# Windowed-attention scores with the token on the partition, the norm of q applied behind them

### What does this kernel compute?

```python
q, k, v = split(shift_tokens(x) @ Wqkv)          # 16 heads of 64
q = l2norm(q) * q_scale;  k = l2norm(k) * k_scale
q = q * cos * scale + rotate_half(q) * sin * scale
k = k * cos * inv + rotate_half(k) * sin * inv
# windows of 32 tokens; the keys of a window are its own 32 and the 32 before
sim = einsum('bhwie,bhwje->bhwij', bq, bk2) * 8.0
attn = softmax(where(mask, -big, sim))
x = x + einsum('bhwij,bhwje->bhwie', attn, bv2) @ Wo
x = x + ffn(shift_tokens(x))                     # layernorm, W1, gelu gate, W2
```

### What does the change do?

Each score block is now one head and one window: 64 head dimensions by 32 tokens of q (at the row half of that head and the column group of that window) against 64 keys. A bank then holds the 8 even or the 8 odd heads, with the token on the partition, and its 32 matmuls replace 16 of double the width. Since a partition is now a token, the inverse norm of q is applied to the shifted scores (two GpSimd multiplies, between the shift and the exponential) and no longer to q before it is turned. q is kept as plain copies, one by VectorE and one by ScalarE, where both copied halves of both chunks. The heads are done as 8 matmuls of 256 columns where there were 4 of 512, with the two row halves in turn; for that x is needed at both row halves, which a DMA inside SBUF provides in place of a second copy by VectorE. The layout of the mask, of the head order and of the places in each engine's order follow. The norm's tile is doubled.

```diff
@@ -90,9 +90,9 @@
         LNG = sb('LNG', [E, DEPTH])
         LNB = sb('LNB', [E, DEPTH])
         B1 = sb('B1', [P, DEPTH, 2 * len(FFC)])
-        BAND = sb('BAND', [P, 2, P])
+        BAND = sb('BAND', [P, 2, 2 * WIN])
         PAST = sb('PAST', [P, 1])
-        bandb = sb('bandb', [P, 2, 4, P], BF16)
+        bandb = sb('bandb', [P, 2, PAIRS, 2 * WIN], BF16)
         SQF = sb('SQF', [E, P])
         VEF = sb('VEF', [E, P])
         RSF = sb('RSF', [E, P])
@@ -119,6 +119,12 @@
             sp.dma_start(WVT[:, :, :], wvt[l]).then_inc(s_vo_in.sem, 16)
             sp.dma_start(WO[:, :, :], wo[l].rearrange('(c p) e -> p c e', p=P)).then_inc(s_vo_in.sem, 16)
+        def swap_x(sp, g):
+
+            sp.wait_ge(s_xkept.sem, s_xkept.at(g))
+            for up in range(2):
+                sp.dma_start(XK[g % 2][rows(up), 2:4, :], XK[g % 2][rows(1 - up), 0:2, :]).then_inc(s_xswapped[g % 2].sem, 16)
+
         def newton(dve, guess, v, done, unit, step):
             if step == 0:
@@ -135,11 +141,11 @@
         T2 = [sb(f'T2{i}', [P, 512]) for i in range(2)]
         SQ = [sb(f'SQ{i}', [P, 512]) for i in range(4)]
         SS = sb('SS', [P, 2 * HEADS])
-        RN = sb('RN', [P, 2 * HEADS])
+        RN = [sb(f'RN{i}', [P, 2 * HEADS]) for i in range(2)]
         RW = sb('RW', [P, 2 * HEADS])
         KL0 = sb('KL0', [P, PAIRS, FRAME])
-        QZ = sb('QZ', [P, PAIRS, 4, 2 * WIN])
-        XK = [sb(f'XK{i}', [P, 2, E]) for i in range(2)]
+        QL = sb('QL', [P, PAIRS, P])
+        XK = [sb(f'XK{i}', [P, 4, E]) for i in range(2)]
         WU0 = sb('WU0', [E, HEADS, E])
         B1L = [sb(f'B1L{i}', [P, 2 * len(FFC)]) for i in range(2)]
         GE = [sb(f'GE{c}', [P, P]) for c in range(len(FFC))]
@@ -230,10 +236,11 @@
         s_guess = sig('s_guess', 4)
         s_rnorm = sig('s_rnorm', 4)
         s_rot = sig('s_rot', 4)
-        s_scaled = sig('s_scaled', 4)
+        s_scaled = sig('s_scaled', 2)
+        s_qscaled = sig('s_qscaled', 2)
         s_qkturned = sig('s_qkturned', 4)
         s_kkept = sig('s_kkept', 2)
-        s_qkept = [sig(f's_qkept{e}', 2) for e in range(2)]
+        s_qkept = [sig(f's_qkept{a}') for a in range(2)]
         s_scores = sig('s_scores', 2)
         s_max = sig('s_max', 2)
         s_shift = sig('s_shift', 2)
...
@@ -321,15 +329,10 @@
             return range(skip(t) // WIN, P // WIN)
-        IN_TURN = (0, 2, 1, 3)
-
-        def turns(g):
-
-            return [i for i, w in enumerate(IN_TURN) if w in windows(g % TILES)] if here(g) else []
-
-        def turns_done(g, i):
-
-            return i + 1 if i == turns(g)[0] else 1
+        def head_of(j):
+
+            r, b = divmod(j, PAIRS)
+            return 4 * (b % 4) + 2 * r + b // 4
         def vo_bank(l, q):
...
@@ -408,12 +414,19 @@
                     t2 = T2[c % 2][:, :].rearrange('p (h a d) -> p h a d', a=2, d=HALF)
                     pool.tensor_tensor(t1, t1, t2[:, :, ::-1, :], ALU.add).then_inc(s_rot.sem, 1)
-                def scale(g, c):
+                def scale_k(g, c):
                     pool.wait_ge(s_rot.sem, s_rot.at(g, c))
                     pool.wait_ge(s_rnorm.sem, s_rnorm.at(2 * g + c // 2))
                     t1 = by_head(T1[:, c, :])
-                    r = RN[:, 8 * c:8 * c + 8].rearrange('p (h j) -> p h j', j=1).to_broadcast([P, 8, DH])
+                    r = RN[g % 2][:, 8 * c:8 * c + 8].rearrange('p (h j) -> p h j', j=1).to_broadcast([P, 8, DH])
                     pool.tensor_tensor(t1, t1, r, ALU.mult).then_inc(s_scaled.sem, 1)
+
+                def scale_q(g, e):
+                    pool.wait_ge(s_shift.sem, s_shift.at(g, e))
+                    pool.wait_ge(s_rnorm.sem, s_rnorm.at(2 * g + 1))
+                    v = by_head(PL[:, e, :])
+                    r = RN[g % 2][:, HEADS + e:2 * HEADS:2].rearrange('p (h j) -> p h j', j=1).to_broadcast([P, 8, DH])
+                    pool.tensor_tensor(v, v, r, ALU.mult).then_inc(s_qscaled.sem, 1)
                 def clamp(g, kind):
                     h = slice(HEADS * kind, HEADS * kind + HEADS)
@@ -423,15 +436,15 @@
                 def inverse_norms(g, kind):
                     h = slice(HEADS * kind, HEADS * kind + HEADS)
-                    u = 2 * g + kind
+                    u, rn = 2 * g + kind, RN[g % 2][:, h]
                     pool.wait_ge(s_guess.sem, s_guess.at(g, 2 * kind + 1))
-                    pool.tensor_tensor(RW[:, h], RN[:, h], SS[:, h], ALU.mult).then_inc(s_rnorm.sem, 1)
+                    pool.tensor_tensor(RW[:, h], rn, SS[:, h], ALU.mult).then_inc(s_rnorm.sem, 1)
                     pool.wait_ge(s_rnorm.sem, s_rnorm.at(u, 0))
-                    pool.tensor_tensor(RW[:, h], RW[:, h], RN[:, h], ALU.mult).then_inc(s_rnorm.sem, 1)
+                    pool.tensor_tensor(RW[:, h], RW[:, h], rn, ALU.mult).then_inc(s_rnorm.sem, 1)
                     pool.wait_ge(s_rnorm.sem, s_rnorm.at(u, 1))
                     pool.tensor_scalar(RW[:, h], RW[:, h], -0.5, 1.5, ALU.mult, ALU.add).then_inc(s_rnorm.sem, 1)
                     pool.wait_ge(s_rnorm.sem, s_rnorm.at(u, 2))
-                    pool.tensor_tensor(RN[:, h], RW[:, h], RN[:, h], ALU.mult).then_inc(s_rnorm.sem, 1)
+                    pool.tensor_tensor(rn, RW[:, h], rn, ALU.mult).then_inc(s_rnorm.sem, 1)
                 def normalise(g, a):
                     pool.wait_ge(s_recip.sem, s_recip.at(g, a))
...
@@ -494,14 +506,12 @@
                         clamp(k, 0)
                         rotate(k, 1)
                         inverse_norms(k, 0)
-                        scale(k, 0)
-                        scale(k, 1)
+                        scale_k(k, 0)
+                        scale_k(k, 1)
+                        rotate(k, 2)
                         clamp(k, 1)
-                        rotate(k, 2)
+                        rotate(k, 3)
                         inverse_norms(k, 1)
-                        scale(k, 2)
-                        rotate(k, 3)
-                        scale(k, 3)
                     if here(k) and k % TILES == 1 and k // TILES + 1 < DEPTH:
                         fold_scales(k // TILES + 1)
@@ -625,19 +635,25 @@
                     elif c < 2:
                         read = (s_gelu, s_gated)[c]
                         pe.wait_ge(read.sem, read.at(g - 3))
-                        pe.wait_ge(s_xkept[c].sem, s_xkept[c].at(g - 1))
+                        if c == 0:
+                            pe.wait_ge(s_xkept.sem, s_xkept.at(g - 1))
                     else:
                         pe.wait_ge(s_shift.sem, s_shift.at(g - 1, c - 2))
                     pe.matmul(FRONT[c][:, :], ZA[:, cols(t)], WQK[l % 2][:, c // 2, c % 2 * 512:c % 2 * 512 + 512], start=True, stop=True).then_inc(s_front.sem, 1)
-                def turn_x(g, back):
-
-                    pe.wait_ge(s_prod.sem, s_prod.at(g, back))
-                    c0 = PAD + g % TILES * P - back * WIN
-                    pe.transpose(UP[back][:, SPARE], ZA[:, c0:c0 + P], ident[:, :]).then_inc(s_xturned.sem, 1)
+                def turn_x(g):
+
+                    pe.wait_ge(s_prod.sem, s_prod.at(g, 0))
+                    for w in range(2):
+                        c0 = PAD + g % TILES * P + (w - 1) * WIN
+                        m = pe.transpose(UP[0][:, CHUNK[2 + w]], ZA[:, c0:c0 + P], ident[:, :])
+                    m.then_inc(s_xturned.sem, 1)
                 def turn_qk(g, c):
-                    pe.wait_ge(s_scaled.sem, s_scaled.at(g, c))
+                    if c < 2:
+                        pe.wait_ge(s_scaled.sem, s_scaled.at(g, c))
+                    else:
+                        pe.wait_ge(s_rot.sem, s_rot.at(g, c))
                     if g == 0:
                         pe.wait_ge(d_res.sem, d_res.at(STEPS - 1 if c == 2 else 0))
@@ -651,26 +667,26 @@
                         m = pe.transpose(QK_TURN[c][:, i * P:(i + 1) * P], T1[:, c, i * P:(i + 1) * P], ident[:, :])
                     m.then_inc(s_qkturned.sem, 1)
-                def scores(g, a):
+                def scores(g, e):
                     l, t = divmod(g, TILES)
-                    if a == 0:
+                    if e == 0:
                         pe.wait_ge(s_const.sem, 11)
                         pe.wait_ge(s_kkept.sem, s_kkept.at(g))
-                    for kept in s_qkept:
-                        pe.wait_ge(kept.sem, kept.at(g, a))
-
-                    pe.wait_ge(s_prod.sem, s_prod.at(g, 2 + a))
+
+                    pe.wait_ge(s_prod.sem, s_prod.at(g, 2 + e))
                     kl, kp = vo_parts(g)
                     if kp:
-                        pe.wait_ge(s_vokept.sem, s_vokept.at(kl, kp[a]))
+                        pe.wait_ge(s_vokept.sem, s_vokept.at(kl, kp[e]))
                     pe.wait_ge(s_b1l.sem, s_b1l.at(l))
-                    pe.matmul(SCORE[a][:, :], identb[:, :], bandb[:, 1 if t == 0 else 0, :, :].rearrange('p c n -> p (c n)'), start=True, stop=False, skip_group_check=True)
-                    for pr in range(4 * a, 4 * a + 4):
```

(155 more changed lines are left out.)

### What does the profiler show before the change?

One profiled execution on the slowest core, in us unless ns is written; L12 is line 12 of the kernel. 1 busy time (PEld: TensorE's weight loads), 2 busy tenths in 40 slices (PEclk: granted clock), 3 DMA queues, 4 the chain that ended last, 5 costly groups with the idle time before them and its releaser, 6 DMA issues.

```text
span 556.4 us, 11511 instructions; the slowest of 8 cores (551.5 to 556.4 us)
## 1 busy us (share of the span) xinstructions
PE 512.2 (92%) x4015; PEld 364.8 (66%) x4015; DVE 389.2 (70%) x880; ACT 316.5 (57%) x688; POOL 291.2 (52%) x438
## 2 busy tenths in 40 slices
PE   8699999999779999999999999999999999989886
PEld 5356765766557667667676676676766766767566
DVE  3344556658577788687787887887877878768734
ACT  2444655454444666657656666565575665655653
POOL 2421433225485574864846846657448566383510
PEclk9889999999898999999999999999999999899999
DMA  8940000020000200032001120030200300000000
GB/s 225 223 150 2 2 1 2 11 67 2 0 1 1 68 11 1 1 114 77 1 2 48 67 78 2 0 110 6 77 2 1 114 3 0 2 1 1 5 1 10
DMA packets 15291, 20.72 MB, mean 37 GB/s; under 512 B 1408, under 2 KB 11908, under 8 KB 14468
## 3 DMA queue, kind: packets, MB, share of 16 engines
q1 hardware_dynamic: 15236, 20.00, 12.0%
HBM read 19.82 MB, written 0.18 MB: 36 GB/s over the span
## 4 chain that ended last, share of the span: by engine, by line
PE 33%; POOL 27%; DVE 20%; issue 11%; ACT 3%; SPq 2%; DMA 1%; DVEq 0%; POOLq 0%
POOL T L416 10%; POOL T L409 10%; DVE NML L1120 4%; PE bank L566 4%; PE bank L673 4%; DVE RSL L1128 4%; DVE T L1097 4%; PE bank L651 3%; PE bank L758 3%; PE bank L718 3%; PE bank L575 3%; ACT PR L922 3%; PE bank L590 2%; DVE SS L1104 2%; DVE T L1096 2%
## 5 line engine op out<-in xcount | busy, mean ns | idle before, releaser
L409 POOL TENSOR_TENSOR T<-T 128x512 f32<-128x512 f32 x72 | 91.9, 1276 | 22.4 <-DVE T L1097 20.9
L440 POOL TENSOR_TENSOR PL<-PL,RIL 128x512 f32<-128x512 f32 x36 | 37.5, 1043 | 115.4 <-DVE RIL L1131 115.4
L416 POOL TENSOR_TENSOR T<-T,RN 128x512 f32<-128x512 f32 x72 | 74.9, 1052 | 6.5
L701 PEld LDWEIGHTS bank<-YS,WU 128*128 128x128 f32 x576 | 69.6, 192 | 7.7 <-issue 7.7
L701 PE MATMUL bank<-YS,WU 128*128 128x128 f32 (+1 forms) x576 | 72.2, 274 | 0.0
L651 PE MATMUL bank<-ident,T 128*128 128x128 f32 x288 | 45.7, 289 | 26.0 <-POOL T L416 18.7
L468 POOL TENSOR_SCALAR PR<-PR,RI 128x512 f32<-128x512 f32 x48 | 32.6, 692 | 66.5 <-DVE RI L1212 66.3
L631 PE MATMUL bank<-WQK,ZA 128*128 128x512 f32 x144 | 66.7, 605 | 0.0
L651 PEld LDWEIGHTS bank<-ident,T 128*128 128x128 f32 x288 | 31.3, 144 | 46.9 <-POOL T L416 25.2
L692 PE MATMUL bank<-PT,XK 64*128 64x512 f32 x132 | 59.6, 641 | 0.0
L922 ACT ACTIVATE PR<-PR,NM 128x512 f32<-128x512 f32 x48 | 34.3, 715 | 43.3 <-DVE NM L1237 43.3
(11 more groups left out here) (117 smaller groups left out, 962.9 us busy)
## 6 DMA issues: line engine op xcount, KB each, us to landing
WQK<-wqk_dram SPq DMA_DIRECT2D x6, 1024.0 KB, 6.7
WVT<-wvt_dram SPq DMA_DIRECT2D x6, 512.0 KB, 5.1
WO<-wo_dram SPq DMA_DIRECT2D x6, 512.0 KB, 6.5
W1S<-w_dram SPq DMA_DIRECT2D x6, 341.0 KB, 7.5
MASK<-mask_dram SPq DMA_DIRECT2D x3, 256.0 KB, 10.7
W2S<-w_dram SPq DMA_DIRECT2D x6, 114.0 KB
WR<-attn_Wr_dram SPq DMA_DIRECT2D x1, 512.0 KB, 11.8
W<-attn_Wk_dram SPq DMA_DIRECT2D x1, 384.0 KB, 5.9
```

The costliest lines, as they stand in the source:

```text
L409: pool.tensor_tensor(t1, t1, t2[:, :, ::-1, :], ALU.add).then_inc(s_rot.sem, 1)
L416: pool.tensor_tensor(t1, t1, r, ALU.mult).then_inc(s_scaled.sem, 1)
L701: m = pe.matmul(MISC[:, part(t, Y)], WU[l % 2][:, h, :], YS[:, h, part(t)], start=h == 0, stop=h == HEADS - 1)
```

### What were the times without the change?

| | before |
|---|---|
| time, median of 3 | 560.81 us |
| the profiled execution, its own time | 558.66 us |
| its span, slowest core (all cores 551.5 to 556.4) | 556.4 us |
| granted TensorE clock, cores | 0.978 to 0.991 |
| busy: TensorE / its weight loads | 512.2 us (92%) / 364.8 us (66%) |
| busy: VectorE / ScalarE / GpSimd | 389.2 (70%) / 316.5 (57%) / 291.2 us (52%) |
| chain that ended last | TensorE 33%, GpSimd 27%, VectorE 20%, issue 11%, ScalarE 3% |

### Did it help?

Run time went up by 8.1%.

The changed kernel took 606.27 us (median of four runs, 599.19 to 607.67) against 560.04 us: a ratio of 1.081, 95% interval 1.071 to 1.091. It is slower by 46 us.

A forecast was written before the change was run, and what follows sets the result against it. The prediction took a ring through several engines, no engine alone, to bound a 22 us slot: about 1.0 us added, about 1.2 us removed, -0.2 us times 17 slots, about -3 us, giving 557.5 us, range 543 to 572.

The forecast's parts named there:

- this reorder: GpSimd's order: rotating the last chunk moves up by a Newton step and a multiply; part of about 1.2 us removed a slot.
- The multiply ahead of the exponential: Between shift and exponential: the 1.05 us q multiply moves there, so the sum of rows comes 0.5 us later.
- The narrow score passes: TensorE's score banks: twice the passes cost 1.1 us more at 35 ns each, or nothing if overlapped; 0.5 us taken.
- The strongest way to the other side: Score banks: narrow passes cost the full 35 ns, both banks come late; some +0.7 us a slot, 572 us; slower overall 0.37.
- The paired heads: TensorE's head passes: all heads of opposite row halves now paired, freeing about 1 us, part of it ahead of XNF.
- The limit by the feed-forward input: Feed-forward products, which need XNF: at most 1.1 us comes free in the slot before that chain binds.
- the score term: Score banks with twice the passes: 0.5 us added a slot, the middle between 1.1 us and nothing.

### Why was the prediction wrong?

The prediction was 557.5 us, slightly faster, with a range of 543 to 572; the kernel took 606.27 us, where it had taken 560.04 us. The step that failed is one left out of the sum: the change also reorders GpSimd's and ScalarE's programs, and the prediction priced only what that frees.

**The main cause.** In GpSimd's order the change puts the clamp of q's squared norms behind the rotation of q's first chunk, 1.27 us later than before. The prediction read this reorder as a gain, since q's chunks are then turned earlier, and did not follow the clamp to its reader. Its reader is ScalarE's guess of the inverse norm, and behind that guess in ScalarE's order stand the copies of two head banks, for which TensorE waits. Summed over the layer part, ScalarE's wait for the clamps of k and q grew from 45.7 to 60.1 us (for q's alone from 26 to 43) and TensorE's wait for head copies from 7.2 to 32.2 us. With the clamp exchanged with that one rotation, and all else as changed, the kernel took 551.85 us with a granted clock of 0.983. With the clamp left late and ScalarE's guess moved behind the head copies it took 543.22 us. So neither the new scores, nor the heads, nor the DMA are the loss; the order is.

**Most of the loss is the clock.** The idle stretches (1.17, 2.24 and 1.84 us in three slots in a row) cost more than themselves: behind 14 of the 17 of the layer part the granted clock fell to 0.50, from 0.5 to 2.1 us after TensorE was at work again, and twelve feed-forward passes took 2.76 us. The clock stayed there for about 3 us in nine of them, 7 us in one, but 17 us in four, with the score banks (1.93 us instead of 1.10) and the projections in that time: 106 us in all at the lower level, where the kernel before had 10. With idle matmuls in these stretches, and the late clamp kept, the feed-forward passes took 1.47 us, the clock was 0.992 to 0.995 and the kernel took 563.57 us. So about 43 us of the loss are half-speed work (45 against the 608.4 us that the changed kernel took on the same chip). The remaining 12 us, down to the 551.85 us with the earlier clamp, are the late copies and what the idle matmuls themselves take, not separated. The prediction had no term for the clock; it took durations at full speed. The two levels are those that the Trainium skill names ("TensorE: Matmul & The Clock Gate", What's actually happening), 1.2 and 2.4 GHz; the trace agrees, with a granted clock of 1.00 ahead of the fall and 0.50 behind it.

**The multiply ahead of the exponential: right.** The forecast was 0.5 us a slot, since half of it hides behind the second shift. From the first shift's start to its sum the trace has 2.01 us before and 2.51 us after, at full clock (about 3.0 us in the slots where the scores run at the lower clock and the second shift itself comes late). How much of the 0.5 us reaches the slot's length no run shows.

**The narrow score passes: mis-sized.** The forecast took half of the 1.1 us that a bank would cost if a pass of half the width still took 35 ns. A bank of 64 passes took 1.10 us, 17 ns each, against 1.11 us for 32: nothing is lost at full clock. With three windows the bank takes the same time, 48 passes in 1.09 us now and 24 in 1.15 before: in each case the fullest column group has 16 passes, about 69 ns each, and the other groups run beside it. The strongest way to the other side, which rested on 35 ns, did not happen, and the kernel was slower for another reason. The Trainium skill ("TensorEngine Tiling (Array Packing)", Instruction Overhead) has about 60 cycles for each matmul, which at 2.4 GHz is an estimated 25 ns. Paid one after the other that would make 1.6 us of 64 passes; the bank took 1.10, so here it is not paid in turn across the column groups, and the measurement decides.

**The paired heads: right.** Two banks of heads now take 1.14 us together in every slot; before, a pair took 1.13 us and a single bank 1.12. All head passes of the layer part went from 59.6 to 38.3 us, 1.2 us a slot where the forecast was about 1. That tiles of different row halves run in parallel is what the Trainium skill states ("TensorEngine Tiling (Array Packing)", Key Properties), and the trace agrees. The DMA that brings x to the other half lands in 2.0 us with a slot's time to do so, and nothing in the trace waits for it.

**The limit by the feed-forward input: right, as far as it went.** The forecast let at most 1.1 us a slot come free before the chain to the feed-forward input binds. TensorE's waits for the q multiplies, 15.3 us in all, are gone, and with the clamp one place forward it waits 7.3 us for the feed-forward input instead of 0.8. The new scheme with the clamp ahead of the rotation is 551.85 against 559.1 us on the same chip (one execution; 560.04 us on the first chip), about 7 us faster where the forecast was 3. Without the score term, 0.5 us in 17 slots and not paid, the forecast would have been about 12 us faster, so its nearness here is in part luck.

**What stays open.** The late clamp alone in the old kernel cost 81 us (640.5 us), more than in the new (46 us over the old kernel, 54 to 56 us over the new one with the earlier clamp). The old kernel's TensorE then also waited 17.6 us for the feed-forward input; how much of the 81 us goes that way was not tried; up to some 70 of them can be the clock, by the estimate from the granted clock (0.874 over 638.6 us, against 0.982 over 556.4). What the guess behind the head copies would do to the old kernel was not tried either, so the 543.22 us cannot be divided between the new scheme and the better order. Three idle stretches of 1.8 to 2.2 us had no fall of the clock behind them, and some falls lasted 17 us and not 3; neither is explained.

### What carries over to other kernels?

When a change moves a small instruction in one engine's order, follow it to its reader and then to all that stands behind that reader in its own queue: here a clamp of 0.20 us, moved by one place, held two copies of head banks and through them TensorE. Price an idle stretch of TensorE by what comes behind it too: here the clock that fell behind the idle stretches cost about 43 us, and the late copies themselves at most some 12 us. When the page shows the clock lower on every core, fill the stretch with idle matmuls once: the run tells about how much is clock, but the matmuls' own time counts against it.

### What did the runs show of the hardware?

The clock fell from 0.5 to 2.1 us after the wait had ended, in the middle of full work, so the slow instructions (the feed-forward passes, and in some slots all up to the next projection) are mostly not those that stood right behind the wait (the turns): reading the slow group alone would have pointed to the wrong place. Idle stretches of 1.17 us were enough for a fall in this kernel, while three of 1.8 to 2.2 us had none. A bank of scores took the same time with 64 passes over four column groups, 48 over three, 32 over two: 1.09 to 1.15 us, 16 passes in the fullest group each time. So its time went by the passes of one group, and not by how many passes there were in all.
